# A graph network in seven passes on one core: loops of four blocks, TensorE's loops begun at other places, an activation table loaded ahead, and 64-wide sums that stream their columns twice

### Which function is being tuned?

```python
# L0: three SAGE layers, 64 -> 128 -> 128 -> 64, mean over the incoming edges
summed = segment_sum(h[src], dst); h = relu(h @ w_self + (summed / deg) @ w_neigh + b)
# L1: two GCN layers, 64 -> 64 -> 64, with weights dis[src] * dis[dst] and a loop on each node
out = segment_sum(norm * (x @ W)[src], dst) + b
# L2: x + relu(relu((x + segment_sum(x[src], dst)) @ W1 + b1) @ W2 + b2)
# L3: messages = mlp([x[src], x[dst], edge]); x = mlp([x, segment_sum(messages, dst)])
x = layernorm(x + L0(x)); x = layernorm(x + L1(x)); x = layernorm(x + L2(x)); x = layernorm(x + L3(x))
```

### Which lines change?

Five edits:

1. With sorted edges the loops of TensorE, VectorE and ScalarE hold four blocks in a turn in place of two (`TURN = 4`), 12 turns in place of 24; in Update VectorE and ScalarE have 11 in place of 23, and six blocks behind them.
2. TensorE's loop in Sage0, Sage2, Gcn1 and Gcn2 begins at another place. What stood at the head of `tensor` is now `front`; it is emitted once ahead of the loop and then at the end of each block for the next. The sequence of matmuls stays the same, and the branch back stands behind sums. Gin, Sage1 and Update keep their place.
3. In Sage0 an activation on one element stands ahead of ScalarE's loop.
4. A sum of 64 columns streams its moving operand twice (`to_broadcast([P, 2, W])`), into its own 64 columns of PSUM and the 64 beside them, which belong to the next tile and are begun anew by it. The last of eight tiles in a bank stays single. Sage0 (65 columns) and Sage1 (128) are as they were.
5. In Gcn2 the nine matmuls of `stay_warm` keep their places between the sums.

```diff
+    TURN = 4
@@ sums
+        def both(ap):
+            return ap.rearrange("p (o w) -> p o w", o=1).to_broadcast([P, 2, W])
@@
         for j in tiles:
             for k in range(2):
-                last = pe.matmul(out(j), hot_matrices(at, j // GT)[:, k, j % GT, :],
-                                 ring[:, bass.ds(places[k][j - first] * W, W)], start=(k == 0), stop=(k == 1))
+                rows = ring[:, bass.ds(places[k][j - first] * W, W)]
+                wide = W == D and j % GT < GT - 1
+                last = pe.matmul(out(j, 2) if wide else out(j, 1), hot_matrices(at, j // GT)[:, k, j % GT, :],
+                                 both(rows) if wide else rows, start=(k == 0), stop=(k == 1))
@@ Pass
-            sums(pe, m, range(q * GT, q * GT + GT), lambda j: ps[q][:, (j % GT) * D:(j % GT + 1) * D],
+            sums(pe, m, range(q * GT, q * GT + GT), lambda j, n: ps[q][:, (j % GT) * D:(j % GT + n) * D],
@@
-            bodies(ve, lambda m, i, u: self.vector(ve, m, i, u, windows))
+            bodies(ve, lambda m, i, u: self.vector(ve, m, i, u, windows), by=TURN if windows else 2)
@@
-            bodies(pe, lambda m, i, u: self.tensor(pe, m, i, u, windows))
+            self.front(pe, 0, 0, 0, windows)
+            bodies(pe, lambda m, i, u: self.tensor(pe, m, i, u, windows), by=TURN if windows else 2)
@@ Sage2
-        def tensor(self, pe, m, i, u, windows):
+        def front(self, pe, m, i, u, windows):
             if windows:
                 for q in range(2):
                     self.collect(pe, *later(m, i, u), q)
+
+        def tensor(self, pe, m, i, u, windows):
             for q in range(2):
                 pe.wait_ge(S(f"out{q}"), now(m))
...
                 pair_products(pe, tp[q], wg1, ps[4 + q]).then_inc(S(f"mm{q}"), 1)
+            self.front(pe, *later(m, i, u), windows)
@@ Sage0
+        def scalar_loop(self, act, windows):
+
+            nc.scalar.activation(stat[:, 1, 4, 0:1], eps_c[:, :], ACT.Relu)
+            super().scalar_loop(act, windows)
@@
         def tensor(self, pe, m, i, u, windows):
+            self.products(pe, m, 3)
+            self.front(pe, *later(m, i, u), windows)
```

More of the change, by code:

```diff
@@ L908, in vector_loop @@
             self.hots(ve, self.ahead - 1, (self.ahead - 1) % 2, windows)
-            bodies(ve, lambda m, i, u: self.vector(ve, m, i, u, windows))
+            bodies(ve, lambda m, i, u: self.vector(ve, m, i, u, windows), by=TURN if windows else 2)
         def scalar_loop(self, act, windows):
-            bodies(act, lambda m, i, u: self.scalar(act, m, i, u, windows))
+            bodies(act, lambda m, i, u: self.scalar(act, m, i, u, windows), by=TURN if windows else 2)
+        def front(self, pe, m, i, u, windows):
+            pass
         def tensor_loop(self, pe, windows):
@@ L1070, in scalar, with front @@
                 nc.scalar.activation(tp[q][:, :], ps[2 + q], ACT.Relu, bias=bg1c[:, :]).then_inc(S(f"ev{q}"), 1)
-        def tensor(self, pe, m, i, u, windows):
+        def front(self, pe, m, i, u, windows):
+            if not exists(m):
+                return
             if windows:
@@ L1136, in scalar, with front @@
                     norm_square(act, m + 1, q, self.pre(1 - u), True)
+        def front(self, pe, m, i, u, windows):
+            if windows:
+                self.collect(pe, *later(m, i, u), 0)
         def tensor(self, pe, m, i, u, windows):
             if windows:
-                for q in range(2):
-                    self.collect(pe, *later(m, i, u), q)
-                    stay_warm(pe, m * 2 + q, 9)
+                stay_warm(pe, m * 2, 9)
+                self.collect(pe, *later(m, i, u), 1)
+                stay_warm(pe, m * 2 + 1, 9)
+            self.front(pe, *later(m, i, u), windows)
     class Gin(Pass):
@@ L1243, in collect_chunk @@
             W = self.pitch
[L1244 removed]
+            sums(pe, m, range(c * CT, c * CT + CT), lambda j, n: ps[c][:, (j % CT) * W:(j % CT + n) * W],
                  W, self.hot_at(u)).then_inc(S(f"agg{c}"), 1)
@@ L1334, in scalar, with products, former, front @@
             neighbours(3)
-        def tensor(self, pe, m, i, u, windows):
+        def products(self, pe, m, c):
+            def former(name):
+                pe.wait_ge(S(f"{name}{(c + 3) % 4}"), now(m) if c else before(m))
+            pe.wait_ge(S(f"rel{c}"), now(m))
+            former("n1")
+            tile_products(pe, tp[c % 2], w1[:, 0:H], ps[6])
+            former("s1")
+            tile_products(pe, tp[c % 2], w1[:, H:2 * H], ps[7]).then_inc(S(f"nmm{c}"), 1)
+        def tensor(self, pe, m, i, u, windows):
+            self.products(pe, m, 3)
+            self.front(pe, *later(m, i, u), windows)
+        def front(self, pe, m, i, u, windows):
+            if not exists(m):
+                return
             def former(name, c):
@@ L1368, in tensor @@
             hidden(1)
-            products(0)
+            self.products(pe, m, 0)
             next_sums(1)
@@ L1709, in vector_loop @@
             self.messages(ve, 0, windows)
-            bodies(ve, lambda m, i, u: self.vector(ve, m, i, u, windows), behind=4)
+            bodies(ve, lambda m, i, u: self.vector(ve, m, i, u, windows), by=TURN if windows else 2, behind=4)
         def vector(self, ve, m, i, u, windows):
@@ L1767, in scalar_loop @@
             self.message_units(act, 0, windows)
-            bodies(act, lambda m, i, u: self.scalar(act, m, i, u, windows), behind=4)
+            bodies(act, lambda m, i, u: self.scalar(act, m, i, u, windows), by=TURN if windows else 2, behind=4)
         def scalar(self, act, m, i, u, windows):
```

15 lines of the change are left out of this document (5 added, 10 removed).

### Where does the old version spend its time?

How to read it: one execution, slowest core, us unless ns; L and a number is a source line. 1 busy time by engine, 2 the same in 40 slices (tenths; PEclk the granted TensorE clock), 3 DMA queues, 4 the chain that set the end, 5 groups by cost and what they waited for, 6 DMA issues and landing times. The chain is left out here.

```text
span 6282.3 us, 130219 instructions
## 1 busy us (share of the span) xinstructions
PE 5525.7 (88%) x39618; PEld 4963.8 (79%) x39619; DVE 4169.7 (66%) x6902; ACT 2249.6 (36%) x6826; POOL 3865.2 (62%) x3226
## 2 busy tenths in 40 slices
PE   3888898969998888978999899969999689999998
PEld 3777777759998788878999899967777567777776
DVE  4444444447776789885666788858888746665655
ACT  0333333322222333330001588843333234444443
POOL 3442442337885666637777677856666377777773
PEclk9999999989999778778888899978888899999998
DMA  1333333335555455543334344432222222222222
GB/s 34 127 121 118 129 112 126 112 123 201 200 201 177 136 161 157 158 142 92 101 101 107 119 141 141 147 80 80 83 85 84 63 58 75 71 71 71 70 72 53
DMA packets 259156, 706.87 MB, mean 113 GB/s; under 512 B 86436, under 2 KB 87620, under 8 KB 236646
## 3 DMA queue, kind: packets, MB, share of 16 engines
q1 hardware_dynamic: 156198, 586.53, 26.5%
q0 software_dynamic: 102848, 119.09, 10.0%
HBM read 389.05 MB, written 314.60 MB: 112 GB/s over the span
## 5 line engine op out<-in xcount | busy, mean ns | idle before, releaser
L664 PE MATMUL ps_all<-arena 128*128 x22400 | 2944.7, 295 | 438.6 <-issue 357.4
L664 PEld LDWEIGHTS ps_all<-arena 128*128 128x128 f32 x22400 | 2871.2, 211 | 548.9 <-issue 543.9
L649 DVE TENSOR_TENSOR arena<-iota,window 128x2048 f32<-128x2048 f32 x708 | 1599.0, 2283 | 30.3 <-issue 24.9
L628 POOL DMA_INDIRECT arena<-n_t,ix_now x800 | 980.4, 1225 | 566.7 <-issue 283.5
L628 POOL DMA_INDIRECT arena<-y_t,ix_now x800 | 996.1, 1245 | 353.9 <-issue 248.3
L628 POOL DMA_INDIRECT arena<-x_rows,ix_now x400 | 453.3, 1133 | 674.1 <-DMA ix_now<-src_ix 413.1
L628 POOL DMA_INDIRECT arena<-x_t,ix_now x400 | 493.5, 1234 | 326.3 <-DMA ix_now<-src_ix 177.1
L1665 POOL DMA_INDIRECT store_a<-x_t,ix_now x400 | 476.5, 1191 | 201.0 <-issue 124.7
L1227 PEld LDWEIGHTS ps_all<-w,tp 128*128 128x128 f32 x4000 | 492.7, 196 | 86.4 <-issue 85.6
L1301 DVE TENSOR_TENSOR store_a<-ps_all,b1r 128x512 f32<-128x512 f32 x200 | 138.3, 692 | 626.3 <-PE ps_all L1227 626.3
L1665 POOL DMA_INDIRECT store_a<-x_t,ix_dst x400 | 450.4, 1126 | 136.8 <-issue 136.5
(11 more groups left out here) (185 smaller groups left out, 7778.5 us busy)
## 6 DMA issues: line engine op xcount, KB each, us to landing
x_t<-store_a SPq DMA_DIRECT2D x150, 512.0 KB, 3.1
load_b<-x_t SPq DMA_DIRECT2D x150, 512.0 KB, 3.3
s_t<-store_a SPq DMA_DIRECT2D x50, 1024.0 KB
n_t<-store_b SPq DMA_DIRECT2D x50, 1024.0 KB
load_a<-s_t SPq DMA_DIRECT2D x50, 1024.0 KB
y_t<-store_b SPq DMA_DIRECT2D x100, 512.0 KB
load_a<-x_cols SPq DMA_DIRECT2D x50, 512.0 KB
s_t<-store_a SPq DMA_DIRECT2D x50, 512.0 KB
```

What stands on the lines that cost most here:

```text
L628: pool.indirect_dma_start(out=slot_rows(at, W, pitch), out_offset=None, in_=table, in_offset=bass.IndirectOffsetOnAxis(ap=ix_now[:, at:at ...
L649: V.tensor_tensor(hot_matrices(at, q), iota[:, :].unsqueeze(1).unsqueeze(1).to_broadcast([P, 2, GT, P]), window[:, :, bass.ds(m * NT + q * ...
L664: last = pe.matmul(out(j), hot_matrices(at, j // GT)[:, k, j % GT, :], ring[:, bass.ds(places[k][j - first] * W, W)], start=(k == 0), stop ...
```

### How fast was the old version?

| | us |
|---|---|
| median of 3 runs | 6260.33 |
| lowest, highest | 6242.03, 6272.64 |
| span of the profiled execution | 6282.3 |
| TensorE busy (matmul) | 5525.7, 88% |
| VectorE busy | 4169.7, 66% |
| GpSimd busy | 3865.2, 62% |
| ScalarE busy | 2249.6, 36% |
| 16 DMA engines | 706.87 MB, mean 113 GB/s |

### What was expected?

Limits differed by pass: GpSimd in Gcn1, Gcn2, Sage1 and Update, VectorE in Sage2, engine chains in Gin and Sage0. Gains 48 + 72 + 92 + 6 + 2 = 220 us gave a 6040 us median, range 5970 to 6130.

### Did it help?

Change in run time: -3.2%.

The changed kernel takes 6051.91 us (median of 4 runs, 6048.39 to 6056.16), the kernel before 6263.97 (6242.03 to 6272.64, one run more than ahead of the prediction): a ratio of 0.9677, 95% interval 0.9651 to 0.9704. The forecast was 6040 in 5970 to 6130. The profiled execution of after has a span of 6048.6 us, that of before 6282.3; the spans differ by 234 us and the medians by 212, because the profiled execution of before was longer than all four of its timed runs (highest 6272.64).

A forecast was written before the change was run, and what follows sets the result against it.

The forecast's parts named there:

- What bounds the kernel: By pass: Gcn1, Gcn2, Sage1, Update at GpSimd's pace; Sage2 by VectorE, sometimes TensorE; Gin and Sage0 chains of engines.
- Rival 1: GpSimd isn't the limit in Gcn1 and Gcn2; these win 120 us more, total 5920; chance 5%.
- busy time plus 0.30 us for each gather: GpSimd's need by pass: Gcn1 601 of 629 us, Gcn2 606 of 664, Sage1 627 of 670, Update 1114 of 1224.
- The copies cost nothing: 64-column sums: streaming columns twice adds nothing, still 112 ns a record at the high clock, set by the weight load.
- rival 4: Doubled operand in sums read slower than a column a cycle; kernel slower, at the low level's pace about 7150; chance 4%.
- They hold the clock: Copies return most of TensorE's clock loss; clocks above 0.95 in all five passes with 64-column sums.
- The tenth that I kept: Sage2: a tenth of the 79 us gain held back for blocks where transposes still wait, giving 72.
- The distance of 13.51 us: Gin: spacing of block starts at the high clock, just covering VectorE's 13.4 us and GpSimd's 12.0.
- (1 - c)L: Most time TensorE can regain in a window of length L at mean clock c: Sage0 73 us, 540 in all.
- Rival 2: Longer loop bodies no longer lie ready at turns, mainly Sage0, Sage2, Gin: 80 to 155 us, total 6120 to 6200; chance 10%.
- Rival 3: The second copy doesn't hold the clock; Sage2 and Gin unchanged, only Sage0's 48 us remain, total 6212; chance 6%.
- From span to median: Whole kernel: the 220 us gain off the 6282.3 span gives 6062; the median, 22 below the span, gives 6040.

The follow-up runs named there:

- e1: The kernel before, with the second copy of the columns of 64-column sums as its only edit: 6103.12 us, ratio 0.975.
- e5: The changed kernel with two blocks in a turn in place of four: 6059.79 us, ratio to before 0.9693.
- e2: The changed kernel with single columns everywhere, so all edits but the copies: 6162.94 us, ratio 0.9841.
- e6: The changed kernel; in Sage2, Gcn1 and Gcn2 VectorE's one-hots read the row of counts from PSUM in place of SBUF: 5887.99 us, ratio to before 0.9419.
- e7: The kernel before, with the row of counts for VectorE's one-hots in PSUM in Sage2, Gcn1 and Gcn2: 6103.63 us, ratio 0.9765.
- e9: e6, with one-hots in Sage1 and Update made by 32 instructions of 128 columns a block in place of two of 2048: 5923.21 us, ratio to before 0.9469.
- e3: The kernel before, with the activation ahead of ScalarE's loop in Sage0 as its only edit: 6224.72 us, ratio 0.994.
- e4: The kernel before, with four blocks in a turn as its only edit: 6201.0 us, ratio 0.9902.
- e8: The changed kernel with columns streamed three times in place of two for tiles 0 to 5 of each eight: 6293.76 us in one run.

### Why was the prediction right?

**What bounds the kernel** held where the sum needed it. Sage2 fell to VectorE's pace and stopped there (e1, e5 and after: 702.5 to 704.6 us). Gcn1 went at GpSimd's: the clock alone gave nothing beyond the scatter (e1, e2 against after), GpSimd alone gave 99 to 111 us (e6, e7). Rival 1 is out by the same runs. One premise was wrong, though it cost the sum nothing: that a gather's 1.90 us beside the one-hots "stays". It was the largest thing to be had in these passes, and e6 took it away.

One step of it was wrong without harm. It put Sage1 and Update down as GpSimd's too, from busy time plus 0.30 us for each gather. In e6 TensorE's waits come to 12.3 us in Sage1, and those for rows to 7.5 us in Update; e9 took GpSimd's need away and neither got shorter, though it made VectorE dearer at the same time. The earlier trace rows hinted at it, with TensorE busy for 652 of 670 and 1152 of 1224 us. Where two engines are both near the limit, the reckoning for one of them doesn't make it the only one. The forecast of 0 held all the same: Sage1 keeps its columns, and in Update the copies cost nothing and the clock stood at 0.98 already.

**The copies cost nothing.** 113 ns a record, as put; rival 4 is out. The Trainium skill (Advanced Engine Details and Errata, PSUM Cachelines) had warned of non-contiguous patterns; in this case a moving operand read twice in blocks of 64, with its results side by side in PSUM, runs at the pace of a single one. A pattern with gaps in PSUM was in no run.

**They hold the clock.** True in Sage2, Gin and Gcn2 (0.98, 1.00, 0.96), less so in Gcn1, which stands at 0.92 where I had asked for 0.95: TensorE has 88 us of idle time there, and by e7 it is after such waits that the clock falls. e1 and e2 leave no doubt on the cause in Sage2 and Gin.

**Sage2, 72 forecast, 78.6 measured.** The tenth that I kept for transposes that still wait wasn't needed: VectorE's waits went altogether, and the gain is the 79 us that they were put at.

**Gin, 92 forecast, 84.7 measured.** The sum was the clock's 112 us less 20 for waits that come and go, and the measured gain leaves 27 for them. The distance of 13.51 us that it leaned on is from a single block that followed a slow one; the 22 short blocks of before have 13.86 in the mean, and the 48 of after 14.13. The rows above show one of the waits, 0.52 us ahead of the second group of sums.

**Sage0, 48 forecast, 52.6 measured.** The 31 us of the table load stand as put: e3 has 36.9 with some clock, and the waits for ScalarE fell by 29.6. The clock's share was mis-sized (and a quarter of 73 is 18, not 17): by (1 - c)L it lost 73 us and loses 35, so up to 38 came back, while the wait ahead of sums grew by 11, which the prediction didn't have. That the sum came within 5 us is in part luck: two misses against each other. e5 against e3 gives the new front 12 us of the whole, little more than the scatter of 9.

**Sage1 and Update, 0 forecast, 7.3 and 6.0 measured.** Sage1 is 695 to 698 us in after, e2 and e4, and 702 to 705 in before, e1, e3 and e5, so some 5 us seem to belong to four blocks in a turn, though e6 and e8 with 699 and 702 blur it. Update's 6.0 lie within its scatter of 16. Neither is settled. The same goes for Gcn1 and Gcn2, 6 and 2 forecast, 6.0 and -1.3 measured: with a scatter of 10 and 13 us these runs bear out that next to nothing was won there, not the 6, and so exact a hit is luck.

**Rival 2** (bodies that don't lie ready) is out by e4 and e5. The Trainium skill (Runtime: NRT & Kernel Launch, Instruction fetch mechanics) left it open between a window of two pages and room for 2048 instructions; no run here shows a price for the longer body. **Rival 3** is out by the clocks of e1 against before.

**From span to median.** I took 22 us off, as if the next profiled execution would also be a long one; after came out 3 above its span. That and the sum's 14 us too few cancelled in part, by luck: 6052 against 6040.

### What carries over to other kernels?

Before costing a slow TensorE, ask pass by pass who would come next, and put GpSimd's pauses behind its DMAs into its need: in Gcn1 53 us less TensorE work gave nothing, in Sage2 VectorE's waits gave all 79. Then ask whether the low clock is a cause or follows from waiting. In Gcn1 it followed, and when the wait was removed the clock returned by itself (e7); in Sage2 and Gin TensorE was what others waited for, and sums with twice the columns, at the same 113 ns a record, held the clock up (e1). Gains of edits that all shorten the same wait don't add: copies alone 154 us, all the rest alone 94, together 205 to 212.

### What was not expected of the hardware?

- Where the second operand of VectorE's comparison lies changed how fast GpSimd's gathers go. With both operands in SBUF, gathers took up to 2509 ns in Gcn1 and 1.23 us in the mean; with one in PSUM 0.98 in the mean. VectorE's instruction itself didn't change (2280 ns in place of 2286).
- Sums of 64 columns do hold the clock up when TensorE doesn't wait: 0.96 in Gcn1 of e7, against 0.83 before.
- A record that streams its block of 64 columns twice takes as long as one that streams it once (113 and 112 ns); one that streams it three times takes 162.
